# Placing tokens at experts by inverting the slot table on the core, in place of scattering rows, in the first of two layers

## The chip, the cores and the metric

The kernel runs on one core of one Trainium2 chip. The metric is the device time of one execution in microseconds (us). The engines are TensorE (PE; its weight loads are PEld), VectorE (DVE), ScalarE (ACT), GpSimd (POOL) and SyncE (SP), which here only issues DMAs.

## The reference, cut to what matters

The input has 32 tiles of 128 tokens with 256 features. Two layers follow each other, each a cross attention and a mixture of experts. The change touches the experts of the first layer only (4 experts, 1024 hidden units, the two best of them for each token), and the DMAs that its attention issues beside its own work.

```python
def _L0_ffn_ref(x, router_w, router_b, w1, w3, w2):   # xf: [4096, 256], e = 4
    logits = xf @ router_w + router_b
    probs = jax.nn.softmax(logits, axis=-1)
    top_p, top_i = jax.lax.top_k(probs, K)             # K = 2
    top_p = top_p / jnp.sum(top_p, axis=-1, keepdims=True)
    gates = jnp.zeros((T, e), xf.dtype).at[jnp.arange(T)[:, None], top_i].add(top_p)
    h = jax.nn.silu(jnp.einsum('td,edf->etf', xf, w1)) * jnp.einsum('td,edf->etf', xf, w3)
    expert_out = jnp.einsum('etf,efd->etd', h, w2)
    return jnp.einsum('te,etd->td', gates, expert_out)

x = x + _L0_xattn_ref(_layernorm(x), ctx_1024, ctx_1024, mask, ...)
x = x + _L0_ffn_ref(_layernorm(x), ...)
```

## The kernel before

The program is a row of blocks. At the end of each all engines meet, and GpSimd clears the semaphores of the block before the next one starts (9 of them behind the router of the first layer, 50 behind its attention, 2 behind `dispatch`).

**Attention, first layer** (`attention`, prefix `a_`). One tile of 128 tokens per turn, 32 turns, with work of several tiles in flight. SyncE's queue holds, in each turn, the load of the context tile two turns ahead (`load_ctx`, L269), in the first turns the loads of x and the three expert weights of 4 MB each (L1066), a write of zeros of 258 KB into the table of slots `slots_in` (`zero_slots`, L277), and the two writes of the finished tile (`keep_x`, L282 and L284).

**Router** (`router`, prefix `r_`). VectorE runs one long chain of small operations over all tokens, each waiting for the one before (`link`): softmax, best two experts, a count of the tokens ahead of each one (two TensorE products, L1144 and L1145), and for each token the two slots that it takes (`m_slot`, L1245). A slot table has 67 tiles of 128 slots, grouped by expert. Beside it ScalarE rounds the 16 pieces of 128x1024 of the gate and up weights to their high parts (L1158).

**Dispatch** (`dispatch`, prefix `d_`). For each of the 32 tiles VectorE normalises the rows twice (L1264, once for each expert of a token) and adds gate and token number (L1266), in a ring of four buffers, and GpSimd scatters both copies into `slots_in` by an indirect DMA each (L1255, 64 in all). In between VectorE makes the remainders of the weights (`rest`, L57: raw less high part), 16 pieces of gate and up weights and, behind the last scatter's rows, 8 of the down weights, whose high parts ScalarE writes over X (L1616).

**Experts** (`experts(routed=True)`, prefix `f0r_`). 67 tiles. SyncE loads the rows of a tile from `slots_in` (L1314); TensorE transposes them (L1346), multiplies in three passes of high and low parts (L1364), and transposes the hidden tile (L1388); VectorE scales the result by the gate (L1519) and writes the token numbers of its rows (L1520); GpSimd adds the rows to `sums` by an indirect DMA (L1571), each behind the one before. Gates and token numbers come from `slots_in` by one DMA of 8-byte pieces (L1324).

The second layer's router holds three remainders on GpSimd (L57) beside the same chain of VectorE; it is not changed.

## Time and profile before

| | us |
|---|---|
| median of 3 runs | 2158.16 |
| lowest, highest | 2157.76, 2166.73 |
| the profiled execution, its own time | 2156.06 |
| its span, first to last instruction | 2154.3 |
| TensorE busy | 1845.0 (86%) |
| VectorE busy | 1125.3 (52%) |
| ScalarE busy | 823.2 (38%) |
| GpSimd busy | 837.8 (39%) |

The profile is of one execution. Its parts are: a page with busy times, the span in 40 slices, the chain of waits that ended last and the costliest groups of instructions; a timeline of instructions with the idle time before each and what ended it; groups by line or by form; and busy times by stretch. Times in a timeline count from the start of the span. The stages lie so: attention of the first layer to 351, its router from 357 to 377, dispatch from 379 to 473, its experts from 476 to about 1132, then the second layer.

### The profile page before, as it was taken

What the parts mean: (1) busy time and instruction counts of PE and PEld (TensorE: products, weight loads), DVE (VectorE), ACT (ScalarE), POOL (GpSimd) and SP (SyncE); (2) the same over time, 40 slices, a digit from 0 to 9 for tenths busy, and PEclk for the clock granted to TensorE, in tenths of its full rate; (3) what the DMA queues carried; (4) which work ended last, traced back from release to release, by engine and by line L of the source; (5) the groups of instructions that cost most, each with busy time, mean ns of one, the idle gap of its engine ahead of it and who ended that gap; (6) DMA issues with size and microseconds to landing.
All of it is one profiled execution on the core that took longest, in us unless ns stands there. A gap on an engine that the chain in (4) does not pass through costs nothing. (4 is left out here: it accounts for less than half of the span.)

```text
span 2154.3 us, 49068 instructions
## 1 busy us (share of the span) xinstructions
PE 1845.0 (86%) x14492; PEld 1563.9 (73%) x14493; DVE 1125.3 (52%) x2561; ACT 823.2 (38%) x1725; POOL 837.8 (39%) x1379
## 2 busy tenths in 40 slices
PE   6999994019999999999994899999739988999997
PEld 4788883008888888888883677777628766888886
DVE  4787875543333333333333666666466664444443
ACT  3666665012222222222221666666532242222222
POOL 4777772761111111111112555555333322333333
PEclk9999997559999999999996999999969998999999
DMA  6621220231111111111113811111012213333332
GB/s 215 218 73 62 73 67 30 86 81 26 28 27 27 29 26 28 27 27 27 27 20 87 290 53 61 49 61 49 31 52 76 73 64 46 52 54 54 52 51 41
DMA packets 138899, 135.63 MB, mean 63 GB/s; under 512 B 30672, under 2 KB 128080, under 8 KB 138832
## 3 DMA queue, kind: packets, MB, share of 16 engines
q1 hardware_dynamic: 112816, 99.75, 15.3%
q0 software_dynamic: 26016, 35.01, 9.6%
q8 instruction: 39, 0.64, 0.1%
q14 instruction: 28, 0.23, 0.0%
HBM read 64.71 MB, written 61.61 MB: 59 GB/s over the span
## 5 line engine op out<-in xcount | busy, mean ns | idle before, releaser
L57 DVE TENSOR_TENSOR f0r_hT_low<-bank,f0r_hT_high 128x512 fp32r<-128x512 f32 x134 | 92.7, 692 | 343.6 <-ACT f0r_hT_high L1447 343.6
L1437 ACT ACTIVATE f0r_sg<-bank 128x512 f32<-128x512 f32 x134 | 80.2, 598 | 482.1 <-PE bank L1364 482.1
L1570 POOL TENSOR_TENSOR f0r_turn_taken<-eps 128x1 f32<-128x1 f32 x67 | 12.3, 184 | 511.7 <-DVE f0r_index L1520 511.7
L1364 PE MATMUL bank<-high,f0r_xT_high 128*128 x536 | 181.8, 421 | 7.1 <-issue 6.4
L727 ACT COPY a_weightsT<-bank 128x512 f32<-128x512 f32 x256 | 147.6, 590 | 73.4 <-PE bank L894 70.4
L1364 PE MATMUL bank<-low,f0r_xT_high 128*128 x536 | 167.9, 394 | 0.0
L1364 PE MATMUL bank<-high,f0r_xT_low 128*128 x536 | 167.2, 393 | 0.0
L722 ACT ACTIVATE a_scores<-a_scores 128x512 f32<-128x512 f32 x256 | 161.4, 642 | 10.5 <-POOL a_scores L388 9.6
L894 PE MATMUL bank<-ident,a_scores 128*128 128x128 f32 x1024 | 155.6, 280 | 2.9 <-issue 2.6
L388 POOL TENSOR_TENSOR a_scores<-a_scores,a_mx 128x512 f32<-128x512 f32 x128 | 131.8, 1040 | 46.0 <-DVE a_mx L523 46.0
L1437 ACT ACTIVATE f1r_sg<-bank 128x512 f32<-128x512 f32 x71 | 42.6, 599 | 256.3 <-PE bank L1364 256.3
L894 PEld LDWEIGHTS bank<-ident,a_scores 128*128 128x128 f32 x1024 | 114.2, 143 | 25.5 <-issue 24.7
L1571 POOL DMA_INDIRECT out<-f1r_y,f1r_index x71 | 110.7, 1560 | 34.2 <-issue 18.7
L1346 PE MATMUL bank<-ident,f0r_xin 128*128 128x128 f32 x134 | 26.1, 277 | 111.2 <-DMA f0r_xin<-slots_in 111.2
L906 PE MATMUL bank<-a_weightsT,a_vsb 128*32 128x128 f32 x2048 | 103.2, 284 | 21.0 <-ACT a_weightsT L727 12.9
L1364 PEld LDWEIGHTS bank<-low,f0r_xT_high 128*128 128x128 f32 x536 | 101.1, 189 | 23.8
L57 DVE TENSOR_TENSOR f1r_hT_low<-bank,f1r_hT_high 128x512 fp32r<-128x512 f32 x71 | 49.1, 691 | 132.6 <-ACT f1r_hT_high L1447 132.6
L1364 PEld LDWEIGHTS bank<-high,f0r_xT_low 128*128 128x128 f32 x536 | 100.9, 188 | 23.6
L1571 POOL DMA_INDIRECT sums<-f0r_y,f0r_index x67 | 104.1, 1553 | 32.4 <-issue 17.4
L1255 POOL DMA_INDIRECT slots_in<-f1s_xin,m_slot x64 | 61.6, 962 | 125.4 <-DVE f1s_xin L1266 115.4
L1364 PE MATMUL bank<-high,f1r_xT_high 128*128 x284 | 97.2, 423 | 5.4 <-issue 4.6
L1570 POOL TENSOR_TENSOR f1r_turn_taken<-eps 128x1 f32<-128x1 f32 x71 | 13.1, 184 | 225.7 <-DVE f1r_index L1520 199.6
(262 smaller groups left out, 4793.6 us busy)
## 6 DMA issues: line engine op xcount, KB each, us to landing
slots_in<-a_zeros SPq DMA_DIRECT2D x64, 258.0 KB, 2.9
f1r_xin<-slots_in SPq DMA_DIRECT2D x71, 128.0 KB, 2.1
f0r_xin<-slots_in SPq DMA_DIRECT2D x67, 128.0 KB, 2.1
a_ctxT<-ctx SPq DMA_DIRECT2D x64, 128.0 KB, 2.1
raw<-L_ffn_w SPq DMA_DIRECT2D x2, 4096.0 KB, 18.7
X<-a_xw SPq DMA_DIRECT2D x64, 128.0 KB, 2.0
sums<-a_xw SPq DMA_DIRECT2D x32, 128.0 KB, 1.8
raw_down<-L_ffn_w SPq DMA_DIRECT2D x1, 4096.0 KB, 23.2
```

Source lines behind the costliest of these rows:

```text
L57: return dve.tensor_tensor(out, whole, high.bitcast(F32), ALU.subtract)
L388: pool.tensor_tensor(s, s, m, ALU.subtract).then_inc(shifted, 1)
L722: act.activation(SM[:, p, j, :], SM[:, p, j, :], ACT.Exp, scale=1.0 if first else D ** -0.5).then_inc(probs, 1)
L727: act.copy(PTs[:, j % 2, :], PT[j % 2][:]).then_inc(pt_copied, 1)
L894: last = pe.transpose(PT[j % 2][:, x * P:(x + 1) * P], SM[:, p, j, x * P:(x + 1) * P], ident[:])
L906: last = pe.matmul(O[x * VROW:(x + 1) * VROW, j * P:(j + 1) * P], vsb[:, p, h, :], PTs[:, j % 2, x * P:(x + 1) * P], start=True, stop=True)
L1255: pool.indirect_dma_start(out=st["xs"], out_offset=bass.IndirectOffsetOnAxis(ap=st["slot"][:, which, t:t + 1], axis=0), in_=rows[:, slot, ...
L1346: last = pe.transpose(XTb[:, c * P:(c + 1) * P], xin[:, p, 0, c * P:(c + 1) * P], ident[:])
L1364: last = pe.matmul(out, lhs(a, c), w(b, c), start=start and number == 0 and c == 0, stop=stop and number == 2 and c == chunks - 1)
L1437: act.activation(sg[:, r, :], Gb[r][:], ACT.Silu).then_inc(silu_done, 1)
L1570: pool.tensor_tensor(turn_taken[:, p:p + 1], core.eps[:], core.eps[:], ALU.add).then_inc(turns, 1)
L1571: pool.indirect_dma_start(out=core.sums[moe.layer], out_offset=bass.IndirectOffsetOnAxis(ap=index[:, p:p + 1], axis=0), in_=y[:, p, :], in ...
```

## The change

- The first layer has no `dispatch` block and no `slots_in`. Its attention writes no zeros except 128 spare rows of the new tensor `rows`.
- In the router block ScalarE normalises each tile of X once (32 operations of 128x256, in a ring of four), and SyncE writes each to `rows`. Behind them ScalarE makes the 8 high parts of the down weights.
- GpSimd makes 16 remainders of gate and up weights and 2 of the down weights in the router block; VectorE makes the other 6 of the down weights, at the block's end.
- The table token to slot is turned into slot to token by matmuls: for each of 32 tiles and 2 choices VectorE writes a one-hot matrix of the slot's row (`hot_row`, 128x128) and two of the slot's tile (`hot_tile`, 128x67 each, times the gate and times the token number), and TensorE sums their products in one bank over 64 steps. The ring between them is four deep. VectorE then makes `gate` and `place` from the sum.
- In the experts block GpSimd gathers the rows of each tile from `rows` by an indirect DMA, two tiles ahead, with indices that VectorE writes (`next_index`). It still issues the additions, each behind the gather of a later tile.

```diff
@@ attention, sync
+            def zero_spare_rows():
+                sp.wait_ge(zeros_set, 1)
+                sp.dma_start(core.rows[nt * P:, :], zeros[:, 0:D]).then_inc(core.zeroed[0], 16)
...
-                if on(i):
+                if not first and on(i):
                     zero_slots(i * 2, 2)
@@ router, gpsimd
+            if not second:
+                link(pool.iota(row_ints[:], pattern=[[1, P]], base=0, channel_multiplier=0))
+                pool.tensor_copy(row_no[:], row_ints[:]).then_inc(consts, 1)
+                link(pool.tensor_tensor(shift_by[:, 0], st["norm"][:, :, 0], st["norm"][:, :, 2], ALU.mult))
+                pool.tensor_scalar(shift_by[:, 1], shift_by[:, 0], -1.0, 0.0, ALU.mult, ALU.add).then_inc(shift_ready, 1)
+                for k in range(16):
+                    high, low, raw = core.pieces(False)(k)
+                    pool.wait_ge(core.high_ready[0], k + 1)
+                    rest(pool, low, raw, high)
+                for k in range(2):
+                    high, low, raw = core.pieces(True)(k)
+                    pool.wait_ge(down_high, k + 1)
+                    rest(pool, low, raw, high)
@@ router, sync
+                for t in range(nt):
+                    sp.wait_ge(rows_ready, t + 1)
+                    sp.dma_start(core.rows[t * P:(t + 1) * P, :], rows[:, t % 4, :]).then_inc(rows_kept[t % 4], 16)
@@ router, tensor
+                for k in range(2 * nt):
+                    pe.wait_ge(hot_ready, k + 1)
+                    pe.matmul(found[:, 0:2 * moe.tiles], hot_row[:, k % 4, :], hot_tile[:, k % 4].rearrange("p f s -> p (f s)"),
+                              start=k == 0, stop=k == 2 * nt - 1).then_inc(hot_used, 1)
@@ router, scalar
+                for t in range(nt):
+                    if t >= 4:
+                        act.wait_ge(rows_kept[t % 4], 16 * (t // 4))
+                    act.activation(rows[:, t % 4, :], core.X[:, t, :], ACT.Identity, bias=shift_by[:, 1, t:t + 1],
+                                   scale=st["norm"][:, t, 2:3]).then_inc(rows_ready, 1)
+                act.wait_ge(rows_ready, nt)
+                for k in range(8):
+                    high, low, raw = core.pieces(True)(k)
+                    act.copy(high, raw).then_inc(down_high, 1)
@@ router, vector
+            for k in range(2 * nt):
+                t, which = divmod(k, 2)
+                if k >= 4:
+                    dve.wait_ge(hot_used, k - 3)
+                dve.tensor_scalar(hot_row[:, k % 4, :], row_no[:], of_slot[:, 0, which, t:t + 1], None, ALU.is_equal)
+                for field in range(2):
+                    last = dve.tensor_scalar(hot_tile[:, k % 4, field, :], tile_no[:, 0:n], of_slot[:, 1, which, t:t + 1],
+                                             st["meta"][:, t, which, field:field + 1], ALU.is_equal, ALU.mult)
+                last.then_inc(hot_ready, 1)
+            dve.wait_ge(hot_used, 2 * nt)
+            link(dve.tensor_copy(st["gate"][:], found[:, 0:n]))
...
+            for k in range(2, 8):
+                high, low, raw = core.pieces(True)(k)
+                dve.wait_ge(down_high, k + 1)
+                rest(dve, low, raw, high)
@@ experts, gpsimd
+            def gather(i, p):
+                wait(pool, gathering, i - 1)
+                pool.wait_ge(index_ready, i + 1)
+                wait(pool, xt_done, i - 1)
+                pool.tensor_tensor(turn_taken[:, 2 + p:3 + p], core.eps[:], core.eps[:], ALU.add).then_inc(gathering, 1)
+                pool.indirect_dma_start(out=xin[:, p, 0, :], out_offset=None, in_=core.rows,
+                                        in_offset=bass.IndirectOffsetOnAxis(ap=from_index[:, p:p + 1], axis=0)
+                                        ).then_inc(x_in[p], 16)
@@ layer
-        if moe.layer == 0:
-            dispatch(core, moe, st)
-        else:
+        if moe.layer == 1:
             experts(core, io, moe, st, routed=False)
```

How the instructions stand on GpSimd from the router's end into the experts, before (L119 are the clears of semaphores; L1255 is a scatter):

```order
L1123 IOTA r_past 128x1
L1124 CAST m_spare<-r_past 128x1
L1077 UNCONDITIONAL_BRANCH
L116 UNCONDITIONAL_BRANCH
L119 ISA x9
L114 UNCONDITIONAL_BRANCH
L1643 UNCONDITIONAL_BRANCH
L1255 DMA slots_in<-d_rows,m_slot 8576x258 x64
L1604 UNCONDITIONAL_BRANCH
L116 UNCONDITIONAL_BRANCH
L119 ISA x2
```

and in the changed kernel (L57 are the remainders):

```order
L1138 IOTA r_past 128x1
L1139 CAST m_spare<-r_past 128x1
L1141 IOTA r_row_ints 128x128
L1142 CAST r_row_no<-r_row_ints 128x128
L1143 TENSOR_TENSOR r_shift_by<-m_norm 128x32
L1144 TENSOR_SCALAR r_shift_by<-r_shift_by 128x32
L57 TENSOR_TENSOR low<-raw,high 128x1024 x16
L57 TENSOR_TENSOR low_down<-raw_down,high_down 128x1024 x2
L1083 UNCONDITIONAL_BRANCH
L116 UNCONDITIONAL_BRANCH
L119 ISA x18
L114 UNCONDITIONAL_BRANCH
```

The 64 scatters are gone, and 18 remainders stand in the router block, where GpSimd had nothing behind its constants. VectorE at the end of the changed router block, behind its last slot numbers (L1295 was L1245); here is where the steps begin:

```order
L1295 CAST m_slot<-r_small 128x32
L1298 TENSOR_SCALAR r_of_slot_i<-m_slot 128x64
L1299 TENSOR_SCALAR r_of_slot_i<-m_slot 128x64
L1300 CAST r_of_slot<-r_of_slot_i 128x128
L1306 TENSOR_SCALAR r_hot_row<-r_row_no,r_of_slot 128x128
L1308 TENSOR_SCALAR r_hot_tile<-r_tile_no,r_of_slot,m_meta 128x67 x2
L1306 TENSOR_SCALAR r_hot_row<-r_row_no,r_of_slot 128x128
L1308 TENSOR_SCALAR r_hot_tile<-r_tile_no,r_of_slot,m_meta 128x67 x2
```

Before, the same place was the end of the block and then the rows of `dispatch`; now 64 steps of three operations follow in the same block.

## Rows read from the trace of the kernel before

**Rows 1.** Busy us (count) of PE, PEld, DVE, ACT, POOL by stretch; granted clock; DMA.
```profile
350.00:478.40 128.40, 1.73 (x8) 1.37 (x8) 70.81 (x183) 23.11 (x25) 74.79 (x80) 0.50 0.19 69
```

**Rows 2.** Timeline (start us, us, engine, line, [idle before <-releaser]): router's end to experts' start.
```profile
379.15 0.73 DVE L1264 TENSOR_SCALAR d_rows<-X,m_norm 128x256 f32<-128x256 f32 x2 [1.68 <-PEq L114]
...
463.44 9.16 DVE L57 TENSOR_TENSOR low_down<-raw_down,high_down 128x1024 fp32r<-128x1024 f32 x8
...
476.37 0.82 SPq L1314 DMA_DIRECT2D f0r_xin<-slots_in  x2
...
478.47 0.69 PE L1346 MATMUL bank<-ident,f0r_xin 128*128 128x128 f32 x2 [111.21 <-DMA f0r_xin<-slots_in]
```

**Rows 3.** The scatters of dispatch (L1255), all 64: from issue to landing.
```profile
DMA to landing us min/median/max: 2.4/2.6/4.9
```

**Rows 4.** Timeline, second layer's router: GpSimd's three remainders, then VectorE's chain beside them.
```profile
1571.04 7.33 POOL L57 TENSOR_TENSOR high<-raw_high,high 128x1024 fp32r<-128x1024 f32 x3 [5.11 <-ACT high L1154]
...
1571.36 2.30 DVE L1189 TENSOR_TENSOR r_big<-r_small,r_idx_rev 128x256 f32<-128x256 f32 x1
1573.70 2.46 DVE L1191 SCALAR_TENSOR_TENSOR r_big<-r_big 128x256 f32<-128x256 f32 x1
1576.19 0.42 DVE L1192 TENSOR_REDUCE r_small<-r_big 128x32 f32<-128x256 f32 x1
1576.64 2.00 DVE L1193 TENSOR_TENSOR r_big<-r_big,r_small 128x256 f32<-128x256 f32 x1
1578.68 0.43 DVE L1194 TENSOR_TENSOR r_big<-r_big,r_idx_rev 128x256 f32<-128x256 f32 x1
```

**Rows 5.** Timeline of dispatch: an operation of VectorE with one input, beside a scatter.
```profile
409.17 0.96 POOL L1255 DMA_INDIRECT slots_in<-d_rows,m_slot  x1 [0.30 <-issue]
...
409.74 0.36 DVE L1266 TENSOR_SCALAR d_rows<-m_meta 128x4 f32 x1
...
411.41 0.15 DVE L1266 TENSOR_SCALAR d_rows<-m_meta 128x4 f32 x1
```

**Rows 6.** Timeline of the first layer's router: two points of it.
```profile
360.90 1.03 ACT L1158 CAST high<-raw 128x1024 fp32r<-128x1024 f32 x1
...
369.26 0.26 DVE L1210 TENSOR_TENSOR r_big<-r_big 128x96 f32<-128x96 f32 x1
```

**Rows 7.** VectorE's groups by form: busy us, mean ns of one | idle before.
```profile
L1519 DVE TENSOR_SCALAR f0r_y<-bank,f0r_meta 128x256 f32<-128x256 f32 x67 | 32.4, 483 | 56.1 <-PE bank L1364 56.0
L1264 DVE TENSOR_SCALAR d_rows<-X,m_norm 128x256 f32<-128x256 f32 x8 | 2.9, 406 | 1.7 <-PEq L114 1.7
L1207 DVE COPY r_big<-bank 128x256 f32<-128x256 f32 x1 | 0.4, 424 | 1.1 <-PE bank L1145 1.1
L570 DVE COPY a_spread<-a_bv 128x128 f32<-128x128 f32 x2 | 0.4, 218 | 0.0
```

**Rows 8.** Timeline: TensorE's two products in the first layer's router.
```profile
366.07 0.77 PE L1144 MATMUL bank<-r_big,r_upper 128*128 128x128 f32 x2 [15.53 <-DVE r_big L1197]
...
366.63 0.64 PE L1145 MATMUL bank<-r_big,r_ones 128*128 128x128 f32 x2
```

**Rows 9.** DMA from 40 to 80 us, in the first layer's attention.
```profile
DMA packets 8240, 14.59 MB, mean 365 GB/s; under 512 B 224, under 2 KB 6185, under 8 KB 8233
```

**Rows 10.** Timeline of the first layer's attention: SyncE's queue, then TensorE.
```profile
63.92 9.81 SPq L282 DMA_DIRECT2D X<-a_xw  x1
...
74.61 0.45 SPq L269 DMA_DIRECT2D a_ctxT<-ctx  x1
...
80.98 1.96 PE L820 MATMUL bank<-a_ctxT,a_wk 128*128 128x128 f32 x8 [2.93 <-DMA a_ctxT<-ctx]
```

**Rows 11.** Timeline of the same stage: L535, which runs once for each tile.
```profile
71.76 0.26 DVE L535 RECIPROCAL a_rsum<-bank 128x16 f32<-128x16 f32 x1 [1.39 <-PE bank L913]
...
86.19 0.26 DVE L535 RECIPROCAL a_rsum<-bank 128x16 f32<-128x16 f32 x1 [6.13 <-PE bank L913]
...
95.87 0.26 DVE L535 RECIPROCAL a_rsum<-bank 128x16 f32<-128x16 f32 x1 [0.94 <-PE bank L913]
```

More of the change, by code:

```diff
@@ L1131, in _ @@
         def _(sp):
+            if not second:
+                for t in range(nt):
+                    sp.wait_ge(rows_ready, t + 1)
+                    sp.dma_start(core.rows[t * P:(t + 1) * P, :], rows[:, t % 4, :]).then_inc(rows_kept[t % 4], 16)
+                for kept in rows_kept:
+                    sp.wait_ge(kept, 16 * nt // 4)
             if second:
@@ L1139, in _ @@
         def _(pe):
-            pe.wait_ge(consts, 7)
+            pe.wait_ge(consts, 7 if second else 8)
             pe.wait_ge(counted, 1)
@@ L1158, in _ @@
                 act.copy(high, raw).then_inc(core.high_ready[moe.layer], 1)
+            if not second:
+                act.wait_ge(shift_ready, 1)
+                for t in range(nt):
[7 more added lines that the diff above has]
+                    act.copy(high, raw).then_inc(down_high, 1)
         @block.vector
@@ L1173, in _ @@
             idx = idx_rev[:].unsqueeze(1).broadcast_to(shape)
-            dve.wait_ge(consts, 7)
+            dve.wait_ge(consts, 7 if second else 8)
             link(tt(LG[:], LG[:], st["norm"][:, :, (2, 1)[moe.layer]].unsqueeze(2).broadcast_to(shape), ALU.mult))
@@ L1284, in experts @@
         y = sb("y", [P, 2, D])
+        gathers = routed and moe.layer == 0
+        if gathers:
+            gate_of, place, from_index = st["gate"], st["place"], sb("from_index", [P, 2], mybir.dt.int32)
+            index_ready = sem("index_ready")
+        elif routed:
+            meta, place = sb("meta", [P, n, 2]), sb("place", [P, n])
+            gate_of = meta[:].rearrange("p s m -> p m s")[:, 0, :]
         if routed:
-            meta, place = sb("meta", [P, n, 2]), sb("place", [P, n])
-            index, turn_taken = sb("index", [P, 2], mybir.dt.int32), sb("turn_taken", [P, 2])
+            index, turn_taken = sb("index", [P, 2], mybir.dt.int32), sb("turn_taken", [P, 4])
         def ring(p, u):
@@ L1320, in body @@
             def body(i, p):
-                if routed and within(i, 0, n):
+                if routed and not gathers and within(i, 0, n):
                     load(i, p)
-                if routed and isinstance(i, int) and i == 1:
+                if routed and not gathers and isinstance(i, int) and i == 1:
                     sp.dma_start(meta[:], st["xs"][:, D:ROW].rearrange("(s p) m -> p s m", p=P)).then_inc(meta_loaded, 16)
@@ L1528, in body @@
                     normalise(i + 1, 1 - p)
+                if gathers and within(i, 0, n - 2):
+                    next_index(i + 2, p)
                 for u in range(U):
@@ L1539, in body @@
                     if u == 0 and within(i, 1, n + 1):
-                        if routed and isinstance(i, int) and i == 1:
+                        if routed and not gathers and isinstance(i, int) and i == 1:
                             places()
@@ L1575, in body @@
             def body(i, p):
-                if within(i, 0, n):
-                    add(i, p)
+                if gathers and within(i, 0, n - 2):
+                    gather(i + 2, p)
+                if within(i, 1, n + 1):
+                    add(i - 1, 1 - p)
+            if gathers:
+                pool.wait_ge(core.zeroed[0], 16)
+                gather(0, 0)
+                gather(1, 1)
             over_tiles(pool, n, body)
@@ L1598, in over_shared @@
             down(6)
-def dispatch(core, moe, st):
-    N, R = f"d{moe.layer}_", 4
-    with ExitStack() as ctx:
-        sem = core.phase_sems(ctx, N)
-        rows = core.sb(N + "rows", [P, R, 2, ROW], ctx)
-        ready, sent, down_high = sem("ready"), core.scattered[0:R], sem("down_high")
-        gate_up, down = core.pieces(False), core.pieces(True)
-        block = ctx.enter_context(core.nc.Block())
-        @block.scalar
-        def _(act):
-            act.wait_ge(ready, moe.nt)
-            for k in range(8):
-                high, low, raw = down(k)
-                act.copy(high, raw).then_inc(down_high, 1)
-        @block.vector
-        def _(dve):
-            def normalise(t, r, turn):
-                wait(dve, sent[r], 32 * turn)
-                slot_rows(dve, core, moe, st, rows[:, r], t).then_inc(ready, 1)
-            def gate_up_low(k):
-                high, low, raw = gate_up(k)
-                dve.wait_ge(core.high_ready[0], 16)
-                rest(dve, low, raw, high)
-            for r in range(R):
-                normalise(r, r, 0)
-            gate_up_low(0)
-            gate_up_low(1)
-            with dve.Fori(1, moe.nt // R) as turn:
-                for r in range(R):
-                    normalise(turn * R + r, r, turn)
-                gate_up_low(2 * turn)
-                gate_up_low(2 * turn + 1)
-            for k in range(8):
-                high, low, raw = down(k)
-                dve.wait_ge(down_high, k + 1)
-                rest(dve, low, raw, high)
-        @block.gpsimd
-        def _(pool):
-            scatter(moe, st, pool, rows, ready, sent)
 def layer(core, io, moe):
@@ L1658, in layer @@
             "packed": sb("packed", [P, moe.turns], mybir.dt.int32),
+            "gate": sb("gate", [P, moe.tiles]), "place": sb("place", [P, moe.tiles], mybir.dt.int32),
             "xs": core.slots_in[moe.layer], "zeroed": core.zeroed[moe.layer],
@@ L1685, in build @@
         core.X, core.high_down = core.twins(("X", F32), ("high_down", F32R), [P, nt, D], stack)
-        core.slots_in = [nc.dram_tensor(f"slots_in{m.layer}", (m.tiles * P, ROW), F32).ap() for m in moes]
+        core.rows = nc.dram_tensor("rows", (nt * P + P, D), F32).ap()
+        core.slots_in = [None, nc.dram_tensor("slots_in1", (moes[1].tiles * P, ROW), F32).ap()]
         core.sums = [nc.dram_tensor("sums0", (nt * P + P, D), F32).ap(), out]
```

38 lines of the change are left out of this document (34 added, 4 removed).

## Prediction

> **What bounds the kernel now.** I read the 40 slices of the page first, for the stages in which TensorE is idle, then the busy times by stretch, then the timeline at both ends of that hole. TensorE is the bound in the expert stages, and there the change takes nothing away. It does take work out of the hole between attention and experts. From 350.00 to 478.40 TensorE is busy for 1.73 of 128.40 us at a granted clock of 0.50, the lower of its two levels (1.2 GHz) [rows 1]. The hole ends with the first transposition of an expert tile at 478.47 [rows 2]. VectorE's chain of the router ends in it 1.68 us before dispatch starts at 379.15, so at 377.47, and SyncE's first load of an expert tile comes at 476.37 [rows 2]. In between the 64 scatters follow each other on GpSimd. So what is late is a chain of VectorE, then of GpSimd, and the question is what the new chain of VectorE is worth.
>
> **The change part by part.** All times are on the clock of the profiled execution.
>
> *GpSimd's 18 remainders beside VectorE's chain.* Of 128x1024 three of them took 7.33 us, 2.44 us each [rows 4]. They can start once ScalarE has the first high part, at 360.90 plus 1.03 [rows 6], plus about 0.5 us for the added constants that VectorE waits for: 362.5. Sixteen of them fill the time to 401.5. What this does to VectorE is the main term. In the second layer VectorE's operations with two inputs in SBUF took 2.30, 2.46 and 2.00 us while those three remainders ran, and 0.43 us directly behind them; a reduction, with one input, took 0.42 us in the middle [rows 4]. Each operation ended when a remainder ended: one goes through per remainder. An operation with one input has been held too, 0.36 for 0.15 us, to the end of a scatter that ran from 409.17 to 410.13 [rows 5], so I count copies from SBUF among the held ones.
>
> From L1186, where the chain stands when the first remainder starts, the first eighteen such operations reach to L1210 at 369.26 (eleven of two inputs, then pairs of L1210 and L1211). From its end, 369.5, to 377.47 [rows 2, 6] 8.0 us of the chain remain. The last two remainders wait for high parts of the down weights. ScalarE makes 16 casts to about 377, then 32 rows: in the ring of four each buffer comes round after some 0.4 us of ScalarE, 0.1 us of waits and 2.6 us of DMA [rows 3], 0.75 us a row, so 24 us, and the high parts come from 402 on. That fits GpSimd's pace: it ends at 401.5 + 2 x 2.44 = 406.4. If ScalarE is later, VectorE goes on freely meanwhile, so the sum hardly moves. The chain ends at 406.4 + 8.0 = 414.4, against 377.5 before. If copies aren't held, 6.4 us remain and it ends 1.6 us earlier.
>
> The Trainium skill, "SBUF — State Buffer", section "SBUF: two separate sides", states that VectorE and GpSimd share one pair of SBUF ports under a lock held for a whole instruction, against a VectorE operation with two SBUF inputs or in a fast mode that uses two ports. By this rule the fp32 copies are held as well: 8.0 us remain. By the two-input rows alone it would be 6.4.
>
> *The 64 steps.* No row has this operation. Each step is one TENSOR_SCALAR of 128x128 with one scalar taken from SBUF and two of 128x67 with two such scalars. The nearest row is L1264, 256 columns and two such scalars: 0.73 us for two, of which the last took 0.41, so 0.32 us from one to the next [rows 2, 7]. What of this goes with the columns? A copy of 128 columns in SBUF takes 218 ns; from PSUM, 256 columns take 424 ns, and with a scalar 483 ns, so a scalar adds 59 ns [rows 7]. L1264's 406 ns for 256 columns is less than the 424 ns from PSUM although it has two scalars, so it runs at two columns a cycle: 133 ns for its columns, 2 x 59 for scalars, and 0.07 fixed. Then the three operations take 0.19 + 0.21 + 0.21 = 0.61 us, and 64 steps 39 us. Lower bound: if all of the 0.32 us goes with the columns at one a cycle (267 ns) and scalars are free, a step is 0.19 + 2 x 0.13 = 0.45 us, 28.8 us in all. Upper bound: three times 0.25 us, 48 us. I take 39, which explains all four rows. TensorE needs 0.56 us from one product of 128 columns to the next at the lower clock [rows 8], 0.58 for 134: it stays just below VectorE's step, and the ring of four hides the distance between them.
>
> Beside it three operations that split the slot number go ahead (0.7 us). Behind the steps come 0.7 us to and from TensorE, six small operations that make gate and place (1.5 us), and six remainders at 9.16 / 8 = 1.145 us [rows 2], 6.9 us. ScalarE's high parts are long done. VectorE's end: 414.4 + 0.7 + 39.0 + 0.7 + 1.5 + 6.9 = 463.2.
>
> *The way into the experts.* With 9 semaphores cleared the way between blocks was 1.68 us [rows 2]; 18 are cleared now, about 2.5 us: 465.7. Before, 2.1 us lay between SyncE's load and the first transposition [rows 2]. Now VectorE writes an index (0.15), GpSimd takes its turn (0.35) and gathers. A gather isn't in the trace; a scatter lands after 2.4 to 4.9 us, 2.6 in the middle [rows 3]. I take 2.6: the first transposition at 465.7 + 3.1 = 468.8 instead of 478.47, a gain of 9.7 us.
>
> *The expert stage.* Each tile's load of 2.1 us moves from SyncE to GpSimd. The 67 tiles lie between 478.47 and about 1132, 9.8 us each; GpSimd is busy with an addition for under 2 of these, and a gather is issued about one tile before its rows are needed. So it is hidden; without that cover it would cost what it is late, for 67 tiles. VectorE's index operation (0.15 us) lies in its idle time. The DMA of gates and token numbers falls away and was hidden. Cost: nothing, bounds 0 and +3 us.
>
> *The zeros.* SyncE stood for 9.81 us at one write behind the weights of 12 MB, issued the context's load only at 74.61, and TensorE waited for it for 2.93 us, then ran colder, 1.96 us for a group [rows 10]. That tile took 86.19 - 71.76 = 14.43 us and the next 9.68 us: a stall of 4.7 us [rows 11]. Without 1.4 MB of zeros ahead in the queue, at the 365 GB/s of this stretch [rows 9], everything there comes about 4 us earlier, more than the 2.93 us. I take 4.5 us; bounds 0 and 4.7.
>
> **Sum:** 9.7 + 4.5 = 14.2 us. The profiled execution took 2156.06 us for a span of 2154.3; the median of the runs is 2158.16, 2.1 above it. 2158.2 - 14.2 = 2144.0.
>
> **The rivals.** What a measurement of this kernel can tell from no change is about 0.5%, 10.8 us: faster means below 2147.4, slower above 2169.
>
> *A step is cheap.* At the lower bound of 0.45 us the hole shrinks by 10 us more: 2134. For it speaks only that the trace has no such operation.
>
> *No fixed price at all.* Another price of a step is two columns a cycle and a small constant whether or not scalars are read: 0.13 + 2 x 0.09 = 0.31 us, 20 us in all, 19 less than mine: 2125. Against it is L1264's 0.32 us, where such a price would give 0.19 [rows 2]. The Trainium skill, "VectorE: DVE Perf Modes", section "The TRN2 errata", gives such a constant, 58 cycles plus the columns over the mode's factor.
>
> *VectorE isn't held.* If 128 columns slip in between remainders, the chain ends at 378 and the hole is 36 us shorter: 2108. The three rows of 2.00 to 2.46 us speak against it.
>
> *The stall in attention stays*, because the weights alone fill the queue: 4.5 us less gain, 2148.5, no difference to be told.
>
> *The ring doesn't hide the round trip.* If each step waits for TensorE's product of the one before, a step is 0.61 + 0.1 + 0.58 + 0.1 = 1.39 us, and 64 of them 89 us, 50 more: 2194. It decides against the change from a step of 0.61 + 14.2 / 64 = 0.83 us on. Four buffers and no other user of the bank speak against it.
>
> *It doesn't do what it says*: gathers late in each tile by 0.2 us, 67 x 0.2 = 13 us: the gain is gone, 2157.
>
> **How the numbers follow.** Forecast 0.55 (its own range 2137 to 2151), cheap step 0.14, no fixed price 0.05, not held 0.06, stall stays 0.10, late gathers 0.04, round trip 0.06. The range for 8 in 10 is 2130 to 2153. Faster: four fifths of the forecast, and the first three rivals, 0.69. Slower: the round trip and little else, 0.07. The rest, 0.24, within 0.5%.
>
> **What would show it.** In the new profile: VectorE's operations with two inputs at 2.0 to 2.5 us until GpSimd's 18 remainders end near 406; the chain's end near 414; steps 0.61 us apart; first transposition near 469, less what attention gains; L535 at an even 9.7 us around 80; a tile still at 9.8 us at most, with TensorE waiting for no gather. Wrong would make it a step far from 0.61 us, a chain that is done by 380, remainders on GpSimd slower than 2.5 us, or rows that leave ScalarE slower than 1.5 us each, since then the six last remainders wait for their high parts.

## The result, and the profile after

The changed kernel takes 2129.52 us, median of 4 runs (2127.04 to 2131.64), beside 2157.96 us for the kernel before: a ratio of 0.9857, 95% interval 0.9833 to 0.988. The forecast was 2144.0 with a range of 2130 to 2153: the direction was right, the gain of 28.4 us twice the 14.2 forecast, and the time lies just below the range. The profiled execution has a span of 2128.7 us, 25.6 less than before.

Line numbers have moved: L541 is L535 of before, L1197 is L1158, L1260 and L1261 are L1210 and L1211, L1429 is L1346, L1447 is L1364, L1602 is L1519.

**The hole.** First the view of busy times by stretch (columns as in [rows 1]) of the changed kernel, then its timeline (attention's last operation and GpSimd first, then VectorE's chain beside GpSimd, the steps and what follows them).

```profile
350.00:465.80 115.80, 42.56 (x132) 32.98 (x132) 100.81 (x271) 40.52 (x57) 47.89 (x39) 0.50 0.11 38
```
```profile
347.88 0.16 DVE L561 TENSOR_SCALAR m_logits<-bank 128x4 f32<-128x4 f32 x1 [0.98 <-PE bank L826]
352.53 0.20 POOL L1124 MEMSET r_upper<- 128x128 f32 x1 [4.55 <-POOLq L114]
358.38 37.50 POOL L57 TENSOR_TENSOR low<-raw,high 128x1024 fp32r<-128x1024 f32 x16 [2.17 <-ACT high L1197]
395.84 4.69 POOL L57 TENSOR_TENSOR low_down<-raw_down,high_down 128x1024 fp32r<-128x1024 f32 x2
...
382.06 2.27 DVE L1254 TENSOR_TENSOR m_meta<-r_small 128x32 f32<-128x32 f32 x1
384.36 0.29 DVE L1257 COPY r_big<-bank 128x128 f32<-128x128 f32 x1
384.69 2.02 DVE L1260 TENSOR_TENSOR r_big<-r_big 128x124 f32<-128x124 f32 x1
386.74 2.20 DVE L1261 COPY r_big<-r_big 128x4 f32<-128x4 f32 x1
...
398.29 2.35 DVE L1260 TENSOR_TENSOR r_big<-r_big 128x96 f32<-128x96 f32 x1
400.68 0.18 DVE L1261 COPY r_big<-r_big 128x32 f32<-128x32 f32 x1
...
408.41 0.18 DVE L1295 CAST m_slot<-r_small 128x32 int32<-128x32 f32 x1
...
409.35 0.29 DVE L1306 TENSOR_SCALAR r_hot_row<-r_row_no,r_of_slot 128x128 f32<-128x128 f32 x1
409.55 0.53 DVE L1308 TENSOR_SCALAR r_hot_tile<-r_tile_no,r_of_slot,m_meta 128x67 f32<-128x67 f32 x2
409.99 0.28 DVE L1306 TENSOR_SCALAR r_hot_row<-r_row_no,r_of_slot 128x128 f32<-128x128 f32 x1
...
451.54 0.23 DVE L1312 COPY m_gate<-bank 128x67 f32<-128x67 f32 x1 [0.91 <-PE bank L1183]
...
453.08 6.90 DVE L57 TENSOR_TENSOR low_down<-raw_down,high_down 128x1024 fp32r<-128x1024 f32 x6
461.70 0.21 DVE L1608 COPY f0r_from_index<-m_place 128x1 int32<-128x1 int32 x2 [1.72 <-PEq L114]
...
462.82 1.25 POOL L1664 DMA_INDIRECT f0r_xin<-rows,f0r_from_index  x1 [0.62 <-issue]
...
465.83 0.69 PE L1429 MATMUL bank<-ident,f0r_xin 128*128 128x128 f32 x2 [14.32 <-DMA f0r_xin<-rows,f0r_from_index]
```

While GpSimd makes its 18 remainders (42.2 us, 2.34 each), 18 operations of VectorE take 1.9 to 2.4 us each: every one with two inputs in SBUF, and every copy from SBUF to SBUF, of 4 columns too. Reductions (0.28 to 0.29 us) and a reciprocal (0.35) are not held, and the copy out of PSUM at 384.36 takes 0.29 in the middle of it. The last held one is L1260 with 96 columns. The chain ends at 408.59, 8.0 us behind the last remainder. The 64 steps are 0.645 us apart (409.35 to 450.63), and the first transposition comes at 465.83, 12.6 us earlier than in [rows 2]. Of these, 2.7 us are attention's, 1.5 the shorter wait of GpSimd for the new block (4.55 us; 6.06 before), and 8.4 the hole's. The two points in the timeline of the kernel before:

```profile
350.57 0.16 DVE L555 TENSOR_SCALAR m_logits<-bank 128x4 f32<-128x4 f32 x1 [0.98 <-PE bank L820]
356.72 0.20 POOL L1109 MEMSET r_upper<- 128x128 f32 x1 [6.06 <-POOLq L114]
```

**Attention.** The rows that answer to [rows 10] and [rows 11], from the timeline of the changed kernel:

```profile
65.96 5.39 SPq L286 DMA_DIRECT2D X<-a_xw  x1
...
72.02 0.45 SPq L269 DMA_DIRECT2D a_ctxT<-ctx  x1
```
```profile
73.81 0.26 DVE L541 RECIPROCAL a_rsum<-bank 128x16 f32<-128x16 f32 x1 [1.39 <-PE bank L919]
...
83.49 0.26 DVE L541 RECIPROCAL a_rsum<-bank 128x16 f32<-128x16 f32 x1 [1.39 <-PE bank L919]
...
93.18 0.26 DVE L541 RECIPROCAL a_rsum<-bank 128x16 f32<-128x16 f32 x1 [0.94 <-PE bank L919]
```

The tile of 14.43 us is gone: 9.68 and 9.69. But the tiles start 2.0 us later than before (no run shows why), so the end gains 2.7. Each trace is of one execution, and this stage varies from one to the next: in the twelve other traces without the zero writes its last operation of VectorE starts between 346.0 and 347.2, and with them at 349.5 (e1) and 351.0 (e4). So the gain at its end is some 2 to 5 us.

**What nothing in the diff asks for.** From the first y (L1519, now L1602) to the last of the 67 tiles in the first layer's routed stage it was 634.8 us before (495.06 to 1129.88) and is 626.3 now (482.58 to 1108.83): 9.62 and 9.49 us a tile. In the second layer's routed stage, whose code the diff leaves as it was, 71 tiles went from 4.95 to 4.88 us each. Together that is 13.3 us. TensorE is busy for 98 to 99% of both stages and no wait shrinks; its products do. Groups by form, before (columns as in [rows 7]), then after:

```profile
L1364 PE MATMUL bank<-high_down,f0r_hT_high 128*128 x536 | 85.6, 282 | 0.8 <-ACT f0r_hT_high L1447 0.8
L1364 PE MATMUL bank<-low_down,f0r_hT_high 128*128 x536 | 85.9, 282 | 0.0
L1364 PE MATMUL bank<-high_down,f0r_hT_low 128*128 x536 | 86.1, 283 | 0.0
...
L1364 PE MATMUL bank<-high_down,f1r_hT_low 128*128 x284 | 45.7, 283 | 0.0
```
```profile
L1447 PE MATMUL bank<-high_down,f0r_hT_high 128*128 x536 | 83.8, 278 | 0.8 <-ACT f0r_hT_high L1530 0.8
L1447 PE MATMUL bank<-low_down,f0r_hT_high 128*128 x536 | 82.6, 276 | 0.0
L1447 PE MATMUL bank<-high_down,f0r_hT_low 128*128 x536 | 82.5, 276 | 0.0
...
L1447 PE MATMUL bank<-high_down,f1r_hT_low 128*128 x284 | 43.8, 276 | 0.0
```

Same shapes, same counts: in the first layer 4 ns less in the first of the three passes of the down products, 6 to 7 in the other two. So the 25.6 us are 4.2 of attention and the block behind it, 8.4 of the hole and 13.3 of the two routed stages, less 0.3 that the rest of the kernel took longer.

### The profile page after: what moved, and what is told of

Its sections match the earlier page's. It is cut to its first block and busy times, and to the rows that moved or that the text cites. A ratio compares the mean times of both kernels' runs of the same rounds, so it can differ in the third digit from the quotient of the medians.

```text
span 2128.7 us, 49449 instructions
## 1 busy us (share of the span) xinstructions
PE 1871.6 (88%) x14620; PEld 1583.7 (74%) x14621; DVE 1158.0 (54%) x2712; ACT 840.2 (39%) x1757; POOL 892.2 (42%) x1471
## 5 line engine op out<-in xcount | busy, mean ns | idle before, releaser
L57 DVE TENSOR_TENSOR f0r_hT_low<-bank,f0r_hT_high 128x512 fp32r<-128x512 f32 x134 | 92.6, 691 | 335.7 <-ACT f0r_hT_high L1530 335.7
L1447 PE MATMUL bank<-high,f0r_xT_high 128*128 x536 | 180.7, 418 | 8.2 <-issue 7.5
L1447 PE MATMUL bank<-low,f0r_xT_high 128*128 x536 | 167.9, 395 | 0.0
L1447 PE MATMUL bank<-high,f0r_xT_low 128*128 x536 | 167.3, 393 | 0.0
L57 DVE TENSOR_TENSOR f1r_hT_low<-bank,f1r_hT_high 128x512 fp32r<-128x512 f32 x71 | 49.1, 691 | 133.4 <-ACT f1r_hT_high L1530 133.4
L1447 PEld LDWEIGHTS bank<-high,f0r_xT_low 128*128 128x128 f32 x536 | 101.1, 189 | 23.3
L1447 PEld LDWEIGHTS bank<-low,f0r_xT_high 128*128 128x128 f32 x536 | 101.2, 189 | 22.9
L1673 POOL TENSOR_TENSOR f1r_turn_taken<-eps 128x1 f32<-128x1 f32 x71 | 13.3, 188 | 220.6 <-DVE f1r_index L1603 170.7
L1447 PE MATMUL bank<-high,f1r_xT_high 128*128 x284 | 96.3, 420 | 6.5 <-issue 5.8
L1581 DVE TENSOR_TENSOR f0r_hid<-bank,f0r_sg 128x512 f32<-128x512 f32 x134 | 92.0, 686 | 8.1 <-PE bank L1447 1.7
```

Source lines behind the costliest of these rows:

```text
L57: return dve.tensor_tensor(out, whole, high.bitcast(F32), ALU.subtract)
L1447: last = pe.matmul(out, lhs(a, c), w(b, c), start=start and number == 0 and c == 0, stop=stop and number == 2 and c == chunks - 1)
L1581: dve.tensor_tensor(hid[:], Ub[r][:], sg[:, r, :], ALU.mult).then_inc(hid_ready, 1)
L1673: pool.tensor_tensor(turn_taken[:, p:p + 1], core.eps[:], core.eps[:], ALU.add).then_inc(turns, 1)
```

## The experiments

Each is an edit of one of the two kernels or of another run's, and was timed beside the kernel before (2158 to 2161 us in these runs), with 4 to 7 executions each, but only two of e9, e10 and e11.

| run | median us | ratio to before, 95% |
|---|---|---|
| e1 before, places shifted | 2144.81 | 0.9936 (0.9913 to 0.9959) |
| e2 after, shifted 64 bytes | 2144.14 | 0.9926 (0.9905 to 0.9947) |
| e3 all remainders on VectorE | 2114.49 | 0.9791 (0.9769 to 0.9813) |
| e4 zero writes back | 2135.52 | 0.9891 (0.9868 to 0.9915) |
| e5 e3 with steps by four | 2107.20 | 0.9752 (0.9731 to 0.9774) |
| e6 GpSimd beside the steps | 2132.49 | 0.9874 (0.9853 to 0.9895) |
| e7 hidden tiles shifted | 2139.62 | 0.9899 (0.9876 to 0.9921) |
| e8 down high parts shifted | 2141.61 | 0.9915 (0.9892 to 0.9938) |
| e9 hidden tiles by 256 and 128 | 2130.78 | 0.9870 (0.9841 to 0.9898) |
| e10 hidden tiles by 512 and 480 | 2132.99 | 0.9880 (0.9851 to 0.9909) |
| e11 result shifted | 2127.81 | 0.9856 (0.9827 to 0.9884) |
| e12 e5, shared stage at 96 | 2106.07 | 0.9749 (0.9726 to 0.9771) |
| e13 e5, shared distance 64 | 2105.48 | 0.9745 (0.9724 to 0.9766) |
| e14 after, 64 bytes ahead of the down high parts | 2133.81 | 0.9881 (0.9857 to 0.9904) |

**Where the 13 us come from.** The change adds two tables (`gate`, `place`) to the layer's tensors, and the tensors that are made behind them move. (A tensor's place is the byte at which it starts in each partition of SBUF; below it is given as what it lies over a multiple of 128 or 256.) e1 makes them in the kernel before and uses them for nothing:

```diff
             "packed": sb("packed", [P, moe.turns], mybir.dt.int32),
+            "gate": sb("gate", [P, moe.tiles]), "place": sb("place", [P, moe.tiles], mybir.dt.int32),
```

> The kernel before with one edit: the change's two small tables are also made in the layer's list of tensors, and nobody uses them. No instruction is added; the high parts of the gate and up weights and all tiles of the experts' stages lie 576 bytes further on in SBUF, as in the changed kernel (32 before, 96 now, over a multiple of 128). Placement theory: TensorE's down products get shorter by the place of their operands alone, so an expert tile of the first layer takes 9.49 us in place of 9.62 (8.6 us over 67 tiles) and the second layer's routed tiles gain 0.07 us each (4.8 us): 2158.0 - 13.4 = 2144.6. Rival, what the change does (gathers in place of loads of rows of 1032 bytes, no dispatch): this kernel still has all that, so 2158.0 and 9.62 us a tile. A third, the position of TensorE's program in memory: also 2158, since no instruction is moved.

Measured: 2144.81, the number of the placement theory, with every scatter still in place. In its trace the two routed stages take 625.6 and 341.6 us, as in the changed kernel (626.3 and 341.8; 634.8 and 346.5 before). e2 is the reverse:

```diff
-            "packed": sb("packed", [P, moe.turns], mybir.dt.int32),
+            "packed": sb("packed", [P, moe.turns], mybir.dt.int32), "pad": sb("pad", [P, 16]),
```

> The changed kernel with one unused tensor of 64 bytes a partition ahead of the weights' high parts: the experts' tiles then begin 32 bytes over a multiple of 128 again, as in the kernel before (they stood at 96). Placement theory, if what counts is the place within 128 bytes: tiles go back to 9.62 us and the whole to 2129.5 + 13.4 = 2142.9. If placement counts but by a coarser unit than 128 bytes, something between 2129.5 and 2143. Rival (gathers in place of loads): nothing moves, 2129.5.

Measured: 2144.14. Groups by form of e1, then of e2:

```profile
L1364 PE MATMUL bank<-low_down,f0r_hT_high 128*128 x536 | 82.6, 276 | 0.0
L1364 PE MATMUL bank<-high_down,f0r_hT_low 128*128 x536 | 82.5, 276 | 0.0
```
```profile
L1447 PE MATMUL bank<-low_down,f0r_hT_high 128*128 x536 | 86.0, 283 | 0.0
L1447 PE MATMUL bank<-high_down,f0r_hT_low 128*128 x536 | 86.1, 283 | 0.0
```

Both say the same: the place is worth 13 to 15 us, in either kernel, and what the change does by itself is the rest. e2 against the kernel before, both with slow places, is 14.3 us by the medians (by the interval of the ratio 11 to 21).

**Which operand.** e7 shifts the transposed hidden tiles hT (and y behind them), e11 only y:

```diff
-        sg, hid, hT = sb("sg", [P, 2, BANK]), sb("hid", [P, BANK]), split("hT", [P, BANK])
+        sg, hid = sb("sg", [P, 2, BANK]), sb("hid", [P, BANK])
+        if routed:
+            sb("gap", [P, (16, 8)[moe.layer]])
+        hT = split("hT", [P, BANK])
```

> The changed kernel with a gap ahead of the transposed hidden tiles alone (the stationary operand of the down products): 64 bytes in the first layer's routed stage, 32 in the second's. Their starts, over a multiple of 128, go from 96 to 32 and to 0; the moving operands stay at 32; gate and up are untouched. If the place of the stationary operand of the down products is what the shift acted through: 276 ns go back to 283 in the first layer, the whole loses 8 to 9 us there: 2138, and 2143 if 0 is as slow as 32 (in the second layer's shared stage it took 281 ns at 0 and at 64). Rival, the place of the gate and up operands or of something else moved by 576 bytes: 2129.5, 276 ns in both.

```diff
+        if routed:
+            sb("gap", [P, 16])
         y = sb("y", [P, 2, D])
```

> The changed kernel with a gap of 64 bytes behind the transposed hidden tiles, so that of the experts' large tiles only the result y (and the small ones behind it) moves, from 96 to 160 over a multiple of 512. In the run with the hidden tiles shifted y moved too. If the hidden tiles' place is the cause: 276 ns in both stages and 2129.5. If y's place is (VectorE writes it, GpSimd's DMA reads it): 281 ns, 2139.

e7: 281 to 282 ns in the first layer, 279 to 282 in the second, 2139.62. e11: 276 to 279 ns and 2127.81, as unshifted. So a shift of the hidden tiles alone brings back 10.1 of e2's 14.6 us, and y has no part in it. The rest is not all in the second layer, where e7 shifts by 32 bytes and not 64: the first pass of the first layer's gate and up products takes 421 ns before and 420 in e2, 418 in the changed kernel and in e7, which leaves their operands where they were. So their place seems to have a small part, which no run tried alone.

e8 then moves the other operand of the down products as well:

```diff
+        core.sb("gap", [P, 16])
         core.X, core.high_down = core.twins(("X", F32), ("high_down", F32R), [P, nt, D], stack)
...
-            "packed": sb("packed", [P, moe.turns], mybir.dt.int32),
+            "packed": sb("packed", [P, moe.turns], mybir.dt.int32), "pad": sb("pad", [P, 16]),
```

> The changed kernel with the down weights' high parts (a moving operand, which share their place with X) moved by 64 bytes, to 96 over a multiple of 128; their low parts stay at 32, and the stationary operands stay at 96 (all behind moved by 128). If the distance of the two operands counts (64 is fast, 0 slow): the passes of the high parts, two of three, take 283 ns and the pass of the low parts stays at 276: two thirds of 13 us lost, 2138. If the place of the stationary operand alone counts: all three stay at 276 to 278 ns, 2129.5.

Measured: 279 to 281 ns in all three passes and 2141.61. Neither theory said that: hT now starts 224 over a multiple of 256, and this number had been taken modulo 128. So e9 and e10 shift hT alone by other amounts (the gap of e7 with 64 and 32, then 128 and 120 elements).

> The changed kernel with a gap ahead of the transposed hidden tiles (the down products' stationary operand), 256 bytes in the first layer's routed stage and 128 in the second's: their starts go from 96 over a multiple of 512 to 352 and to 224; the moving down weights stay. If their place within 128 bytes decides (the runs so far leave it open: 96 is fast, 32, 0 and 64 slow, and 96 with both operands moved was slow): 276 ns in both stages, 2129.5. If the place within 256 decides: 276 in the first layer, 280 or more in the second, 2129.5 + 2 to 5 = 2132 to 2134. If within 512 or more: slow in both, 2136 to 2142.

> The same with a gap of 512 bytes in the first layer and 480 in the second: starts at 96 and at 64 over a multiple of 512. If the place within 512 bytes (or less) decides, the first layer stays at 276 ns and the second goes to 280 or more: 2132 to 2134. If the absolute place decides, both are slow: 2136 to 2142.

Groups by form of e9, then of e10:

```profile
L1450 PE MATMUL bank<-low_down,f0r_hT_high 128*128 x536 | 82.6, 276 | 0.0
...
L1450 PE MATMUL bank<-low_down,f1r_hT_high 128*128 x284 | 44.9, 279 | 0.0
```
```profile
L1450 PE MATMUL bank<-low_down,f0r_hT_high 128*128 x536 | 82.6, 276 | 0.0
...
L1450 PE MATMUL bank<-low_down,f1r_hT_high 128*128 x284 | 45.0, 281 | 0.0
```

A shift by 256 or by 512 bytes changes nothing, one by 128 or 480 does: by these shifts the place of hT counts modulo 256 in these stages. With the moving operand at 32, the second and third pass take 276 ns with hT at 96, 279 to 280 at 224 and at 128, 280 to 281 at 64, 281 to 283 at 160 and 282 to 283 at 32. e12 puts the shared stage of the second layer at 96 too, in the kernel of e5 (below):

```diff
-        sg, hid, hT = sb("sg", [P, 2, BANK]), sb("hid", [P, BANK]), split("hT", [P, BANK])
+        sg, hid = sb("sg", [P, 2, BANK]), sb("hid", [P, BANK])
+        if not routed:
+            sb("gap", [P, 56])
+        hT = split("hT", [P, BANK])
```

> The kernel of e5 with a gap of 224 bytes ahead of the transposed hidden tiles of the second layer's shared stage, so that these too start 96 bytes over a multiple of 256, the one place that has been fast in the two routed stages; in every run so far they lay elsewhere (0, 64 or 192 over it) and took 280 to 282 ns. If the rule found in the routed stages is one of the engine: 276 to 278 ns there too, 384 products of 5 ns less, 2 us, so 2105. If it belongs to the routed stages alone: 281 ns and 2107.

It did not get faster: 283 ns, from 281. (The list of earlier places in this expectation is wrong: in the changed kernel and in e5 the shared stage's tiles lay at 128, as the shifts of e12 and e13 imply, not at 0.) All points then fitted one more reading, the distance between the two operands modulo 256, with 64 the fast one. e13 (the gap of e12 with 8 elements) and e14 (only the first line of e8) put it to the test.

> The kernel of e5 with a gap of 32 bytes ahead of the transposed hidden tiles of the second layer's shared stage: they start 160 over a multiple of 256, the moving weights of that stage at 96, a distance of 64. If the distance decides: 276 to 278 ns for its 384 down products, as in the routed stages, 2 us less than e5: 2105. If the absolute place does, with 96 as the only fast one, or if the shared stage has no fast place: 281 ns or more, 2107.

> The changed kernel with 64 unused bytes ahead of the down weights' high parts, which moves these and all behind them. Over a multiple of 256 the hidden tiles start at 160 (slow in e2 and e7), the high parts at 96 (distance 64) and the low parts still at 32 (distance 128). If the distance decides: in both routed stages the two passes over high parts stay at 276 to 278 ns, and the pass over low parts takes 281 to 283; a third of 13 us lost, 2134. If the absolute place of the stationary operand decides: all three at 281 to 283 and 2129.5 + 13 = 2142.

Groups by form of e13, then of e14:

```profile
L1452 PE MATMUL bank<-high,f1s_hT_low 128*128 128x256 f32 x128 | 20.1, 279 | 0.0
```
```profile
L1447 PE MATMUL bank<-high_down,f0r_hT_high 128*128 x536 | 83.5, 278 | 0.8 <-ACT f0r_hT_high L1530 0.8
L1447 PE MATMUL bank<-low_down,f0r_hT_high 128*128 x536 | 85.7, 282 | 0.0
L1447 PE MATMUL bank<-high_down,f0r_hT_low 128*128 x536 | 85.1, 282 | 0.0
```

e13 is faster than at the other two places (283 and 281), but it gets 279 to 280 and not 276. In e14 one of the two passes at the distance of 64 is fast, though hT's absolute place is one that was slow elsewhere (160), and the other isn't. So neither the absolute place nor the distance alone is the rule. But e14 lies as e2 does, with hT at 160, except for the down weights' high parts, X and the small tables of the layer: 64 bytes further on the first pass takes 278 ns in place of 282. Of these only the high parts are an operand of that pass, so the moving operand's place counts as well; the rule is open.

**Who holds the chain.** e3 takes the 18 remainders from GpSimd's list and puts them at the end of VectorE's:

```diff
-                for k in range(16):
-                    high, low, raw = core.pieces(False)(k)
-                    pool.wait_ge(core.high_ready[0], k + 1)
-                    rest(pool, low, raw, high)
-                for k in range(2):
...
-            for k in range(2, 8):
+            for k in range(16):
+                high, low, raw = core.pieces(False)(k)
+                dve.wait_ge(core.high_ready[0], k + 1)
+                rest(dve, low, raw, high)
+            for k in range(8):
```

> The changed kernel with GpSimd's 18 remainders moved to the end of VectorE's list, so VectorE makes all 24. Held theory (while a remainder runs on GpSimd, one operation of VectorE goes through per remainder): the chain runs on its own pace from 358.4, and ends 15.1 us later, as in the kernel before from L1186 on, near 373.5 in place of 408.6. Then 41.3 us of steps, 2.4 of tail and 24 remainders of 1.15 us (27.6): VectorE ends near 445 in place of 460.0, and the time falls by 15.1 us to 2114.4. Rival, the slow operations of the chain have another reason (the ring of SyncE's row stores, ScalarE, memory): the chain still ends near 408.6, and 18 more remainders on VectorE cost 20.7 us: 2150.

Measured: 2114.49, the held theory's number. The timeline of e3 shows the chain's end at 373.64, forecast 373.5, with its operations free again:

```profile
364.19 0.17 DVE L1253 COPY r_big<-r_big 128x4 f32<-128x4 f32 x1
...
373.46 0.18 DVE L1287 CAST m_slot<-r_small 128x32 int32<-128x32 f32 x1
```

e6 lets GpSimd keep its remainders, but beside the steps:

```diff
+                pool.wait_ge(hot_ready, 1)
                 for k in range(16):
```

> The changed kernel, but GpSimd begins its 18 remainders only when the first step's operands are there, so they run beside the 64 steps and not beside the chain. The chain ends near 373.6, as in e3. If a tensor_scalar from SBUF is held as the chain's copies and operations of two inputs were: 18 remainders of 2.35 us (42 us) let 18 of the 192 operations through, the other 174 take 0.215 each, the steps end near 454, and with 2.4 of tail and 6.9 of remainders VectorE ends at 463: 2132. If it isn't held: the steps end at 415.7, VectorE at 425, 35 us ahead of the changed kernel: 2094. Both at 0.5 each: no row so far shows a tensor_scalar of VectorE beside a remainder of GpSimd.

Measured: 2132.49, the held case. In e6's timeline a tensor_scalar with its scalar in SBUF waits as the others do:

```profile
373.55 20.80 POOL L57 TENSOR_TENSOR low<-raw,high 128x1024 fp32r<-128x1024 f32 x9 [19.22 <-DVE r_hot_tile L1309]
373.57 4.68 DVE L1309 TENSOR_SCALAR r_hot_tile<-r_tile_no,r_of_slot,m_meta 128x67 f32<-128x67 f32 x2
...
378.18 2.42 DVE L1307 TENSOR_SCALAR r_hot_row<-r_row_no,r_of_slot 128x128 f32<-128x128 f32 x1
```

So a remainder on GpSimd costs VectorE 2.34 us less the operation that goes through, both beside the chain and beside the steps: the chain ends 35.0 us later than in e3, 1.9 us for each of the 18. On VectorE a remainder costs 1.15.

**What bounds a step.** In the changed kernel the profile shows both engines busy through the steps. e5 makes the operands of four steps with four operations (`to` and `of` repeat a small operand without a copy of it):

```diff
-                dve.tensor_scalar(hot_row[:, k % 4, :], row_no[:], of_slot[:, 0, which, t:t + 1], None, ALU.is_equal)
...
+                link(tt(in_tile[:], of(tile_no[:, 0:n], n), to(of_slot[:, 1, which, t:t + 4], n), ALU.is_equal))
+                tt(hot_row[:, b % 2], of(row_no[:], P), to(of_slot[:, 0, which, t:t + 4], P), ALU.is_equal)
...
+                    last = tt(hot_tile[:, b % 2, field], in_tile[:], to(st["meta"][:, t:t + 4, which, field], n), ALU.mult)
```

> The kernel of e3 (VectorE makes all 24 remainders, 2114.5) with the one-hot operands of four steps made by four operations of VectorE over 4x128 or 4x67 elements, in place of twelve. The 64 products stay. In the changed kernel a step took 0.645 us and both engines were busy. VectorE bounds the step: an operation of 512 elements is worth some 0.66 us and three of 268 some 0.42 each, 0.46 us a step, 30 us in all: 10 us less than 41.3 with the start of the first batch, 2104. TensorE bounds it: a product of 128x128 by 128x128 in single precision at clock 0.50 came 0.56 us behind the one before it (L1144 and L1145 of the kernel before), so 0.585 with 134 columns, 37.4 us and 1.9 for the first batch: only 2 us less, 2112.

Measured: 2107.20, between VectorE's 2104 and TensorE's 2112; the trace decides. The timeline of e5, then its busy times in two stretches of the steps:

```profile
386.80 1.19 PE L1177 MATMUL bank<-r_hot_tile,r_hot_row 128*128 128x134 f32 x8 [0.78 <-DVE r_hot_tile L1307]
388.76 1.19 PE L1177 MATMUL bank<-r_hot_tile,r_hot_row 128*128 128x134 f32 x8 [0.78 <-DVE r_hot_tile L1307]
```
```profile
378.00:382.00 4.00, 3.95 (x17) 3.58 (x17) 3.48 (x9) 3.57 (x8) 0.00 (x0) 0.50 0.66 218
386.00:390.00 4.00, 2.39 (x17) 1.98 (x16) 3.72 (x10) 3.71 (x8) 0.00 (x0) 1.00 0.69 228
```

Four steps take 1.96 us, 0.49 each, and TensorE waits 0.78 of them for VectorE. The bound that I gave TensorE, 0.585 us a product, did not hold. The clock did not stay at 0.50, but that is not all: at 0.50 too, from 378 to 382, 17 records (two to a product) took 3.95 us, some 0.46 a product. At the same granted clock a product came only every 0.645 us in the changed kernel. So VectorE bounded the step there as well, and some of TensorE's busy time was waiting.

**The zero writes.** e4 puts the 33 writes back on SyncE, to a buffer that nobody reads:

```diff
-                if not first and on(i):
+                if on(i):
                     zero_slots(i * 2, 2)
-                if not first and isinstance(i, int) and i == 1:
+                if isinstance(i, int) and i == 1:
                     zero_slots(2 * nt, moe.tiles - 2 * nt)
```

> The changed kernel with the 33 zero writes of a slot buffer put back on SyncE in the first layer's attention, to a buffer nobody reads. Theory: they and they alone filled SyncE's queue there, so the tile of 14.4 us around 80 us of the trace comes back (4.7 us of stall, of which the trace of the changed kernel shows 2.7 us as gain at attention's end) and with it the 1.5 us of the end of the block: 2129.5 + 2.7 to 4.2 = 2132 to 2134. Rival, the gain at attention's end comes from something else (later loads, fewer semaphores): 2129.5.

Measured: 2135.52, 6.0 us above the changed kernel and 1.5 above the range expected; 5.1 in the profiled spans. The wait for the router's block is long again too, 6.31 us. The timeline of e4 has the long write and the long tile again:

```profile
64.69 9.91 SPq L286 DMA_DIRECT2D X<-a_xw  x1
...
75.28 0.49 SPq L269 DMA_DIRECT2D a_ctxT<-ctx  x1
```
```profile
72.54 0.26 DVE L541 RECIPROCAL a_rsum<-bank 128x16 f32<-128x16 f32 x1 [1.39 <-PE bank L919]
...
86.63 0.26 DVE L541 RECIPROCAL a_rsum<-bank 128x16 f32<-128x16 f32 x1 [5.80 <-PE bank L919]
```

The best version that came out of this is e5 (with e13's gap 2105.48, which e5's 2107.20 can't be told from): 22 us faster than the changed kernel.

## Why the prediction was wrong, and where it was right

- *The expert stage: "Cost: nothing, bounds 0 and +3 us".* This is the step that failed. The stage gained 8.6 us, and the second layer's routed stage, on which I had no term at all, 4.7. I looked only at what runs beside TensorE there (gathers, the index, DMA), and never at where the new tables push the operands of its products. e1 and e2 show that this is the whole of it: 13 to 15 us of the 28.4.
- *The sum of the rest.* e2, the change with slow places as before, is 14.3 us faster than before; the forecast was 14.2. That the two agree so closely is in part luck: e2's interval is 11 to 21 us, and in the traces the first transposition comes 12.6 us earlier in the changed kernel and 12.2 in e2. The zeros gave 4.2 of the 12.6 (forecast 4.5) and the hole 8.4 (forecast 9.7).
- *VectorE held, one operation per remainder.* Right, to the operation: the last held one is L1210 (now L1260) with 96 columns, copies are held, 8.0 us remain. Remainders took 2.34 us and not 2.44, which gives 1.8 us back. The rival of an unheld VectorE falls with the rows of the changed kernel, and with e3 and e6. The Trainium skill, "SBUF — State Buffer", section "SBUF: two separate sides", whose lock rule I had weighed, agrees with the trace, e6's tensor_scalars included. The Trainium skill, "VectorE: DVE Perf Modes", section "Why PSUM operands drop a tier", says that an operand in PSUM rules out the mode with two SBUF ports, and the copy from PSUM of 0.29 us between held ones agrees.
- *The 64 steps: 0.61 us each, 39.0 in all.* Measured 0.645 and 41.3: the term was 2.3 us too small. The start-to-start times are 0.20, 0.22 and 0.22 us where I had 0.19, 0.21 and 0.21. Most of that is a slip in the working and not in its rule: the three prices (two columns a cycle, 59 ns for a scalar, 0.07 us fixed) add up to 0.64 us a step. TensorE's 0.58 for a product was too high (some 0.46 at the same clock in e5), which changed nothing here. Both cheap rivals (0.45 and 0.31 us) and the ring that doesn't hide (1.39) are out.
- *The way into the experts.* 1.72 us for the block (2.5 forecast, by the number of semaphores, which didn't matter) and 4.13 from the first index to the transposition (3.1 forecast; the gather is issued 1.1 us behind the index and takes 2.8). The two misses, 0.8 less and 1.0 more, nearly cancel: luck. TensorE waits for no other gather than the first, so the rival of late gathers is out.
- *The zeros: 4.5 us.* In the trace 2.7 us at attention's end and 1.5 behind it; by e4 5 to 6. The size was right, and the stall of that tile is gone, so its rival is out. But the sum was right for partly other reasons: I had counted only the tile that stalled, not the 2.0 us by which the tiles come later, nor the 1.5 behind the stage's end.
- *The range.* It ended at 2130, on the assumption that any error would lie in the priced steps. A stage of 1000 us in which TensorE never waits had an error of 1.3% in it, and no term of the range stood for that.

## What to carry to other kernels

A tensor that is added or dropped can move the ones behind it, and in the stages bound by TensorE a shift of 64 bytes was worth 0.7% of the kernel here. So compare the mean time of unchanged products before and after a change, before crediting the gain to it, and time the old kernel once with the new layout. Here, work of GpSimd on SBUF beside a chain of small operations of VectorE was paid with a VectorE that got one held operation through per GpSimd instruction: look whether VectorE would do the work itself in less (here 1.15 us against 1.9).

## What the runs showed of the hardware that I had not expected

- A product of 128x128 by 128x256 in a row of equal ones took 276 to 283 ns by the place of its operands in SBUF, all else the same: 96 over a multiple of 256 for the stationary one is fast in the routed stages, a shift of it by 256 or 512 bytes changes nothing, one of 32 to 128 costs 3 to 7 ns in the second and third pass. The moving one's place has a part in it (e14 beside e2). What the rule is, and why, stays open.
- In the steps of the changed kernel TensorE was shown busy for 40.86 of 42.00 us (409 to 451) at a granted clock of 0.50, the level of 1.2 GHz, with one product each 0.645 us. In e5 its first products, some 0.46 us apiece at 0.50 (378 to 382), were followed by a granted clock of 0.91 from 382 to 386 and of 1.00, the level of 2.4 GHz, from 386 on, although with four products at a time and gaps of 0.78 us between it was then busy for only 2.39 of 4.00 us. A high busy share in the profile thus did not go with the higher level: part of it was waiting.
